# Scores of the attention stages: one head's rows in one half of the array, each transposed unit whole before the score unit beside it

## The edit

Each T and S matmul now contracts over the rows of one head, which lie in one half of the array's rows. A T unit takes the two heads of one row half, as two matmuls of 256 columns; the S unit behind it takes a head of the other row half. The T unit is issued whole, then the S unit. The zero halves of the query operands, their memsets and the zero rows in DRAM are gone. A causal mask, until now one matmul of the identity with the mask, becomes two matmuls over 64 rows each, which pick one half of the mask with `sel64`. In the last part the rows of maxima are kept in the two halves through `mpt_own`. ScalarE's and VectorE's instructions keep their number and their shapes, but for the copy and the split of the maxima in the last part; the order of the heads changes.

```diff
-        mask_qk = sb("mask_qk", [P, P], BF16)
-        mask_kq = sb("mask_kq", [P, P], BF16)
+        sel64 = sb("sel64", [P, 2, P], BF16)
+        mask_qk = sb("mask_qk", [P, 2, P], BF16)
+        mask_kq = sb("mask_kq", [P, 2, P], BF16)
...
+        mpt_own = sb("mpt_own", [P, 2, P], BF16)
...
-        qst, qss = (arenaA[:, lo:lo + 2048].bitcast(BF16).rearrange("p (g j e n) -> p g j e n", g=QUADS, j=2, e=2)
+        qst, qss = (arenaA[:, lo:lo + 1024].bitcast(BF16).rearrange("p (g j n) -> p g j n", g=QUADS, j=2)
                     for lo in (4096, 6144))
...
+        def s_plan(c):
+            order, at = [], {(True, 0): 0, (True, 1): 0, (False, 0): 0, (False, 1): 0}
+            k = 0
+            for i in range(c.NT):
+                while k < (i + 1) * c.NS // c.NT:
+                    e, own = 1 - i % 2, k >= 16 * c.cross
+                    if at[(own, e)] == (2 if own else 8):
+                        e = 1 - e
+                    r = at[(own, e)]
+                    at[(own, e)] += 1
+                    order.append((e, r, None, None) if own else (e, r // 4, r // 2 % 2, r % 2))
+                    k += 1
+            return order
...
         def attn_pe(pe, c):
             s = c.at
 
-            def s_unit(b, g, k):
+            def s_half(b, g, k, m):
 
                 idx_c = g * c.NS + k
-                if k == 0:
+                if k == 0 and m == 0:
                     pe.wait_ge(s.kq_loaded[g], lin(b, 16 * c.nkq, 16 * c.nkq))
-                if not (isinstance(b, int) and b == 0 and idx_c < 2):
+                if m == 0 and not (isinstance(b, int) and b == 0 and idx_c < 2):
                     pe.wait_ge(s.s_free, lin(b, QUADS * c.NS, idx_c - 1))
                 bk = 2 * (idx_c % 2)
-                if c.cross and k < 16:
-                    j, qt, half = k // 4, k // 2 % 2, k % 2
-                    e, hp = j % 2, j // 2
-                    for m in range(2):
-                        k0 = SSTART[2 * half + m]
-                        last = pe.matmul(psum[:, bk + m, 0:SC], qst[:, g, hp, e, qt * P:(qt + 1) * P],
-                                         kst[:, g, hp, k0:k0 + SC], start=True, stop=True)
-                else:
-                    j = k - 16 * c.cross
-                    e, hp = j % 2, j // 2
-                    ps = psum[:, bk, :]
-                    pe.matmul(ps[:, 0:P], qss[:, g, hp, e, 0:P], kss[:, g, hp, 0:P], start=True, stop=False,
+                e, hp, qt, half = s_part(c, k)
+                rows, half64 = slice(64 * e, 64 * e + ROWS), slice(64 * e, 64 * e + 64)
+                ps = psum[:, bk, :]
+                if half is not None:
+                    k0 = SSTART[2 * half + m]
+                    last = pe.matmul(psum[:, bk + m, 0:SC], qst[rows, g, hp, qt * P:(qt + 1) * P],
+                                     kst[rows, g, hp, k0:k0 + SC], start=True, stop=True)
+                elif m == 0:
+                    pe.matmul(ps[:, 0:P], qss[rows, g, hp, 0:P], kss[rows, g, hp, 0:P], start=True, stop=False,
                               skip_group_check=True)
-                    pe.matmul(ps[:, 0:P], ident16[:, :], mask_qk[:, :], start=False, stop=True, skip_group_check=True)
-                    pe.matmul(ps[:, P:3 * P], qss[:, g, hp, e, P:T], kss[:, g, hp, :], start=True, stop=False,
+                    for h in range(2):
+                        pe.matmul(ps[:, 0:P], sel64[half64, h, :], mask_qk[half64, h, :], start=False, stop=(h == 1),
+                                  skip_group_check=True)
+                else:
+                    pe.matmul(ps[:, P:3 * P], qss[rows, g, hp, P:T], kss[rows, g, hp, :], start=True, stop=False,
                               skip_group_check=True)
-                    last = pe.matmul(ps[:, 2 * P:3 * P], ident16[:, :], mask_qk[:, :], start=False, stop=True,
-                                     skip_group_check=True)
-                last.then_inc(s.s_filled, 1)
-
-            def t_unit(b, g, u, hp):
-
-
-                idx_c = g * c.NT + 2 * u + hp
-                if u == 0 and hp == 0:
+                    for h in range(2):
+                        last = pe.matmul(ps[:, 2 * P:3 * P], sel64[half64, h, :], mask_qk[half64, h, :], start=False,
+                                         stop=(h == 1), skip_group_check=True)
+                if m:
+                    last.then_inc(s.s_filled, 1)
+
+            def t_half(b, g, u, e, hp):
+
+                idx_c = g * c.NT + 2 * u + e
+                if u == 0 and e == 0 and hp == 0:
                     if c.cross:
                         pe.wait_ge(s.m_loaded[g], lin(b, 16 * c.nm, 16 * c.nm))
                     elif isinstance(b, int) and b == 0 and g == 0:
                         pe.wait_ge(s.misc_done, 1)
                     else:
                         pe.wait_ge(s.misc_done, misc_index(*((b, g - 1) if g else (b - 1, 3)), "Mb") + 1)
-                if not (isinstance(b, int) and b == 0 and idx_c < 2):
+                if hp == 0 and not (isinstance(b, int) and b == 0 and idx_c < 2):
                     pe.wait_ge(s.p_ready, lin(b, QUADS * c.NT, idx_c - 1))
                 own, t, m, n = seg(c, u)
-                ps = psum[0:m, 4 + idx_c % 2, 0:2 * n].rearrange("p (e q) -> p e q", e=2)
+                half64 = slice(64 * e, 64 * e + 64)
+                ps = psum[0:m, 4 + idx_c % 2, 0:2 * n].rearrange("p (j q) -> p j q", j=2)
                 if own is not None:
-                    pe.matmul(ps, kss[:, g, hp, own * P:(own + 1) * P], qss[:, g, hp, :, own * P:T], start=True, stop=False,
-                              skip_group_check=True)
-                    last = pe.matmul(ps[:, :, 0:P], ident16[:, :], mask_kq[:, :].unsqueeze(1).to_broadcast([P, 2, P]),
-                                     start=False, stop=bool(c.cross), skip_group_check=True)
+                    rows = slice(64 * e, 64 * e + (ROWSM if c.cross else ROWS))
+                    pe.matmul(ps[:, hp, :], kss[rows, g, hp, own * P:(own + 1) * P], qss[rows, g, hp, own * P:T],
+                              start=(hp == 0), stop=False, skip_group_check=True)
+                    for h in range(2):
+                        last = pe.matmul(ps[:, hp, 0:P], sel64[half64, h, :], mask_kq[half64, h, :], start=False,
+                                         stop=bool(c.cross) and hp == 1 and h == 1, skip_group_check=True)
                     if not c.cross:
-                        for e in range(2):
-                            last = pe.matmul(ps[:, e, :], pick[:, hp, e, :], mrow[:, g % 2, own * P:T], start=False,
-                                             stop=(e == 1), skip_group_check=True)
-                else:
-                    last = pe.matmul(ps, kst[:, g, hp, t * P:t * P + m], qst[:, g, hp, :, :], start=True, stop=True)
-                last.then_inc(s.t_filled, 1)
+                        last = pe.matmul(ps[:, hp, :], pick[half64, hp, e, :], mrow[half64, g % 2, own * P:T],
+                                         start=False, stop=(hp == 1), skip_group_check=True)
+                else:
+                    rows = slice(64 * e, 64 * e + ROWSM)
+                    last = pe.matmul(ps[:, hp, :], kst[rows, g, hp, t * P:t * P + m], qst[rows, g, hp, :],
+                                     start=True, stop=True)
+                if hp:
+                    last.then_inc(s.t_filled, 1)
 
             def pv_unit(b, g, u):
...
+                    je = j % 2 * 2 + j // 2
                     if own is not None:
                         o0 = T * c.cross + own * P
-                        last = pe.matmul(psum[32 * j:32 * j + VC, 6, o0:o0 + n], vs[:, g % 2, own, j, :], pr[:, j, 0:n],
+                        last = pe.matmul(psum[32 * j:32 * j + VC, 6, o0:o0 + n], vs[:, g % 2, own, j, :], pr[:, je, 0:n],
                                          start=(own == 0), stop=(own == 1), skip_group_check=True)
                     else:
-                        last = pe.matmul(psum[32 * j:32 * j + VC, 6, 0:T], vq[0:m, g % 2, t, j, :], pr[0:m, j, :],
+                        last = pe.matmul(psum[32 * j:32 * j + VC, 6, 0:T], vq[0:m, g % 2, t, j, :], pr[0:m, je, :],
                                          start=(t == 0), stop=(t == KT - 1), skip_group_check=True)
...
             def emit(b, g, events=None):
-                for ev in events or timeline(c, b, g):
+                evs = events or timeline(c, b, g)
+                for n, ev in enumerate(evs):
                     kind = ev[0]
                     if kind == "T":
-                        t_unit(b, g, ev[1], ev[2])
+                        beside = n + 1 < len(evs) and evs[n + 1][0] == "S"
+                        for half in range(2):
+                            t_half(b, g, ev[1], ev[2], half)
+                        if beside:
+                            for half in range(2):
+                                s_half(*ahead(b, g, 2), evs[n + 1][1], half)
                     elif kind == "S":
```

(76 more changed lines are left out.)

8 lines of the change are left out of this document (removed).

## The computation

```python
scale = 1.0 / np.sqrt(D)                                    # D = 8, H = 16, T = 256, TC = 1601
att = jnp.where(causal, jnp.einsum('bhqd,bhkd->bhqk', q, k) * scale, -jnp.inf)
y = jnp.einsum('bhqk,bhkd->bhqd', jax.nn.softmax(att, axis=-1), v)
attc = jnp.einsum('bhqd,bhkd->bhqk', qc, kc) * scale        # 256 x 1601 scores for each head
y = y + jnp.einsum('bhqk,bhkd->bhqd', jax.nn.softmax(attc, axis=-1), vc)
x = x + y.transpose(0, 2, 1, 3).reshape(B, T, C) @ Wp + bp
```

## Where the time went without the edit

| what | value |
|---|---|
| median of 3 runs | 5109.12 us (5107.27 to 5116.19) |
| profiled execution: its time beside its span on the page | 5107.27 us (the fastest of the three), 5107.3 us |
| TensorE (PE) busy | 4566.1 us, 89% |
| VectorE (DVE) busy | 3444.5 us, 67% |
| ScalarE (ACT) busy | 2879.8 us, 56% |
| exponentials (L831), 3840 | 2081.3 us |
| maxima of cross scores (L862), 2048 | 2004.3 us |
| S matmuls of the cross part (L699), 4096 | 1069.9 us |
| T matmuls of the cross part (L739), 3328 issued | 1065.0 us |
| PV matmuls (L757), 13312 | 1071.2 us |

### Its profile

The page is one execution under the profiler, slowest core; times in us unless marked ns, Lnnn a source line. Parts: engine busy times, 40 slices in busy tenths (PEclk is TensorE's granted clock), DMA queues, the critical chain, the costliest instruction groups (busy, mean ns, idle before and its releaser), DMA issues. The chain is left out here.

```text
span 5107.3 us, 109896 instructions
## 1 busy us (share of the span) xinstructions
PE 4566.1 (89%) x35272; PEld 2458.4 (48%) x35780; DVE 3444.5 (67%) x6196; ACT 2879.8 (56%) x5320; POOL 194.2 (4%) x446
## 2 busy tenths in 40 slices
PE   3879999999999997999967899999999966996999
PEld 1523333333333335888845233333333324665998
DVE  6567777777777774555564888888888868774322
ACT  3636666666666674333335577777777752442554
POOL 3000000000000000000000000000000000000000
PEclk8979999999999997999978899999999988996999
DMA  5922111211221111000029212122221203111000
GB/s 182 283 70 51 45 44 45 51 45 45 45 50 46 39 35 50 1 0 0 0 63 302 55 42 47 41 49 45 46 47 41 47 28 120 41 40 50 1 0 17
DMA packets 272463, 286.87 MB, mean 56 GB/s; under 512 B 24612, under 2 KB 212728, under 8 KB 271224
## 3 DMA queue, kind: packets, MB, share of 16 engines
q1 hardware_dynamic: 272216, 283.20, 21.5%
HBM read 173.62 MB, written 108.31 MB: 55 GB/s over the span
## 5 line engine op out<-in xcount | busy, mean ns | idle before, releaser
L831 ACT ACTIVATE arenaA<-psum 128x512 f32<-128x512 f32 (+2 forms) x3840 | 2081.3, 581 | 1055.5 <-PE psum L739 846.6
L862 DVE TENSOR_REDUCE mp<-psum 128x1 f32<-128x802 f32 x2048 | 2004.3, 990 | 549.7 <-PE psum L699 532.3
L699 PE MATMUL psum<-kst,arenaA 128*128 128x401 bf16 x4096 | 1069.9, 344 | 76.9 <-DMA kss<-ks_d 24.7
L739 PE MATMUL psum<-arenaA,kst 128*128 128x512 bf16 (+1 forms) x2947 | 1065.0, 388 | 60.9 <-issue 55.3
L757 PE MATMUL psum<-arenaA,arenaB 128*32 128x256 f32 x13312 | 1071.2, 394 | 13.3 <-ACT osb L841 7.6
L739 PEld LDWEIGHTS psum<-arenaA,kst 128*128 128x128 bf16 (+1 forms) x3328 | 292.0, 99 | 776.9 <-ACT arenaA L831 609.3
L699 PEld LDWEIGHTS psum<-kst,arenaA 128*128 128x128 bf16 x4096 | 402.3, 99 | 411.2 <-issue 63.4
L1242 PEld LDWEIGHTS psum<-arenaA,arenaB 128*128 128x128 f32 x4096 | 537.1, 191 | 45.4 <-ACT arenaB L1301 1.6
L1242 PE MATMUL psum<-arenaA,arenaB 128*128 (+1 forms) x4096 | 540.7, 275 | 0.9 <-ACT arenaB L1301 0.8
L757 PEld LDWEIGHTS psum<-arenaA,arenaB 128*32 128x32 f32 x13312 | 262.9, 108 | 572.4 <-issue 426.7
L1367 DVE SCALAR_TENSOR_TENSOR arenaB<-psum,stat,arenaB 128x512 f32<-128x512 f32 x256 | 191.7, 749 | 281.5 <-ACT arenaB L1296 273.3
(11 more groups left out here) (168 smaller groups left out, 4214.0 us busy)
## 6 DMA issues: line engine op xcount, KB each, us to landing
kx_d<-arenaB SPq DMA_DIRECT2D x96, 400.2 KB
kst<-kx_d SPq DMA_DIRECT2D x256, 150.1 KB
kst<-kx_d SPq DMA_DIRECT2D x256, 100.1 KB
vx_d<-arenaB SPq DMA_DIRECT2D x32, 768.0 KB
arenaB<-vx_d SPq DMA_DIRECT2D x32, 768.0 KB
arenaA<-qx_d SPq DMA_DIRECT2D x256, 51.0 KB
arenaA<-qs_d SPq DMA_DIRECT2D x256, 51.0 KB
arenaB<-in_ctxT SPq DMA_DIRECT2D x32, 400.2 KB, 5.3
```

Source lines behind the costliest of these rows:

```text
L699: last = pe.matmul(psum[:, bk + m, 0:SC], qst[:, g, hp, e, qt * P:(qt + 1) * P], kst[:, g, hp, k0:k0 + SC], start=True, stop=True)
L739: last = pe.matmul(ps, kst[:, g, hp, t * P:t * P + m], qst[:, g, hp, :, :], start=True, stop=True)
L831: act.activation(p_ring[0:m, grp % 4, 2 * hp:2 * hp + 2, 0:n], psum[0:m, 4 + idx_c % 2, 0:2 * n].rearrange("p (e q) -> p e q", e=2), ACT.E ...
L862: dve.tensor_reduce(mp[:, g % 2, half, qt, je:je + 1], psum[:, bk:bk + 2, 0:SC], AX.XY, ALU.max)\
```

## Measured

The edit cost 9.0% of the run time.

The changed kernel took 5567.8 us in the median (5550.6 to 5606.3, four runs), the kernel before 5110.7 us (5107.3 to 5116.2). The ratio is 1.090, with a 95% interval of 1.086 to 1.095; the forecast was 4965 us.

What follows compares the result with a forecast made beforehand. TensorE was taken to bound the attention stages. Savings of 148 us (cross) and 120 (first), less 28 (last), made 240 us at most; some 60% kept, 145 us, gave 4965 us, range 4870 to 5160.

Steps and rivals of the forecast that it cites:

- TensorE bounds the attention parts: Cross and self attention: TensorE sets the time, busy 392.77 of 400 us and 189.84 of 200, VectorE 328.65 and 159.11.
- Row halves run side by side: Attention stages: matmuls of opposite row halves were expected to overlap on TensorE, as column tiles of the value matmuls already do.
- the forecast's two overlaps of 0.11: Second half of a transposed-score unit beside the score unit behind it, 0.11 us; neighbouring transposed-score units overlap as much.
- Some 148 us off in the cross part, of which 60% is kept: Cross attention: overlaps save 2.3 us a quad, 148 us over 64 quads; of all parts' 240 us some 60% counted on.
- 56 us instead of 120: First attention: 25 overlaps save 2.75 us, less 0.88 for doubled masks; net 1.87, 120 us off.
- Masks cost 28 us net in the last attention: Last attention: masks as two 64-row matmuls add 0.88 us, overlaps give 0.44 back; 28 us lost.
- The clock: Attention stages: the granted clock was read as near full before the change; the forecast's savings include no clock loss.
- The way to slower: Halves don't overlap, or granted clock falls with half-filled rows; kernel ends near 5215 us; chance of slower 0.19.
- the 113 us: Cost of the doubled masks alone in the slower case: 2 x 64 x 0.88 us.
- The order of issue: Attention stages: transposed-score units are issued whole, so only the second half, 256 columns, 0.11 us, can overlap the score unit behind.

## Review

### Why the prediction was wrong

**Main cause.** The changed kernel is slower because TensorE's clock falls to 0.50 at a pause and the half-row matmuls (score matmuls on 48 to 64 rows) are then slow to bring it back: 51 to 147 us in the cross attention, never in the last one. The mean clock of the cross stretch fell from 1.00 to 0.64, that of the last attention from 1.00 to 0.50. With the loop of the cross part written out, so that TensorE never pauses at its turn, the cross part took 1110 us instead of 1571 and the kernel 5109 instead of 5568. With 24 full-row matmuls of 256 columns added near the start of each batch row of the cross and the last attention the kernel took 5061 us, the cross part 1262 and the last attention 340 instead of 528.

**TensorE bounds the attention parts: right.** It was busy 390 of 400 us in the cross stretch after the change too.

**Row halves run side by side: right, and more than forecast.** The forecast had only the second half of a transposed unit beside the score unit. The trace shows the score matmul 0.01 us behind the first half. At full clock a pair of transposed units with one score unit took 1.24 us instead of 1.45; the forecast's two overlaps of 0.11 make 1.23.

**Some 148 us off in the cross part, of which 60% is kept: too low for a full clock.** Without pauses this part takes 1110 us, 181 less than before. VectorE, at 82% before, went to 92% and did not hold it up. The first part gave 56 us instead of 120, at a clock of 0.92 instead of 0.97; in two other kernels with the same instructions in that part it gave 13 and 101. It has a pause at each turn of its loop before and after the change.

**Masks cost 28 us net in the last attention: not seen.** Interleaved, at full clock, that part took 293 us with the doubled masks, and 297 before. Masks over 128 rows between half-row matmuls cost far more, 0.16 us from start to start instead of 0.055: the kernel took 6103 us.

**The clock: the step that failed.** The sum held the near-full clock of the kernel before for the changed kernel too. The way to slower named a fall of the clock with half-filled rows, but gave it no price of its own: the 113 us beside it were those of the masks at a full clock (with 5109 they make 5222, not 5215). The fall cost 461 us in the cross attention (1571 against 1110 with the loop written out) and some 235 in the last (528 against 293 at full clock, with the halves interleaved). At half the clock a pair takes 2.22 us instead of the 1.24 of full clock and the 1.45 of before. Two things were missing. The first is that the turn of the cross part's loop would become a pause: 13 pauses of 1.6 to 3.3 us, none before. They are only 34 us themselves. With all score matmuls over 128 rows, in the new order and with 13 such pauses, the cross part took 1355 us, 64 more than before. The second is what follows a pause. With full rows the clock was low for 3 to 7 us at most behind each pause of that kernel's cross part. With half rows it was low for 51 us, or for 123 to 147 where the next pause fell near or into the stretch, and for all of the last attention, which it entered low. Half-row work does hold a full clock: with the loop written out the whole cross part stood at 1.00, and with the added matmuls a 200 us window of the last attention. It can also bring it back faster: in the first part of the changed kernel most low stretches lasted 7 or 20 us. Why it takes longer in the cross part stays open.

It isn't emptiness in the records that keeps the clock down. In the 42 us behind a pause TensorE was busy for 42.00. With every score matmul in the same row half, so that none ran beside another, it was busy 99% of the time, at 0.50 throughout the first and the cross attention, and the kernel took 7896 us. With all of them over 128 rows, half of the operand's rows zeros, the clock was 0.94. The Trainium skill, "TensorE: Matmul & The Clock Gate", Part 1, has the clock set by how busy the engine has been recently. The trace agrees for the fall at the pause. For the recovery the busy time of the records does not decide, since TensorE was busy by them and the clock stayed at 0.50. What it does follow is not shown. It never came in the attention parts with no two score matmuls side by side, and in the last attention it came with the halves interleaved and with the 24 full-row matmuls added, but not with masks over 128 rows among half-row matmuls. No run put half-row matmuls where those 24 were added.

**The order of issue** was taken for the limit of the overlap. With the halves of the two units interleaved the cross part took 1572 us, as in the changed kernel (1571). The last attention, where a transposed half is four matmuls, took 293 us at full clock instead of 528 at the low one, and the kernel 5383. So in the last attention the title's order, each transposed unit whole, is part of the loss, some 235 us.

### What to carry to other kernels

Packing the array by row halves shortens the work at full clock, and it also makes the engine slow to get its clock back. So price it at both levels of the clock, and look in the trace for each pause in its way: turns of loops, starts of stages. Take the pauses away, or put some full-row matmuls behind each, before judging the packing. Keep matmuls of 64 and of 128 rows apart in the stream, and where units are several matmuls long, issue the halves in turns.

### What the runs showed of the hardware

- A clock of 0.50 can last with TensorE busy all the time: busy 498 of 500 us in one window with all score matmuls in one row half, and 521 of 529 us in the last attention of the changed kernel.
- By its record a matmul can start ahead of one that was issued before it, when the two use different row halves: the score matmul at 1000.32, the transposed half issued before it at 1000.43.
- A step between 64-row and 128-row matmuls costs about 0.1 us: starts 0.16 us apart against 0.055.
- The turn of the cross part's loop is a pause in some builds and not in others: none before the change (q8 201 packets), 13 after it (340), none with masks over 128 rows (220). In these three, and with all score matmuls over 128 rows (13 pauses, 335), many instruction packets and pauses go together. With all score matmuls in one row half there were 340 packets and no pause of 1 us in the cross part, at a clock of 0.50, so the packets alone don't tell. By the Trainium skill, "Runtime: NRT & Kernel Launch", section Instruction fetch mechanics, a taken branch to code that is no longer held stalls for a fetch; that fits, and the kernel with the loop written out, without a pause of 1 us, shows that the turn is what pauses; that it is a fetch no run shows. Why the turn pauses in one build and not in another, with the same TensorE instructions in it, stays open. So does the measure of activity that the clock follows: no run varied the number of rows between 64 and 128.
